# Expert rows of a mixture-of-experts layer: DMA transposes in place of TensorE transposes

## What was changed

The transposes on TensorE (`rows_t`) and the copies on VectorE (`rows_e`) are gone with their semaphores and their PSUM banks. The sync engine instead issues two DMA transposes for each expert, each of half its rows, from the table in DRAM to `xgt`. They wait for the first layer of the expert before the previous one to be done with this place of `xgt`. The plain load of the rows shrinks to the last four words of each, the weights and numbers.

```diff
@@ m_sp
+                wait(sp, "f1d", NQ * (n - 1))
+                for hf in range(2):
+                    wait(sp, f"xtd{hf}", 16 * n)
+                    r0 = n * CAP + hf * HALF
+                    sp.dma_start(xgt[:, place, :, hf * HALF:(hf + 1) * HALF], xg_d[r0:r0 + HALF, 0:D].bitcast(F16),
+                                 transpose=True).then_inc(S[f"xtd{hf}"], 16)
                 wait(sp, "xld", 32 * n)
-                wait(sp, "gtp", NX * (n - 1))
                 wait(sp, "sel", 4 * (n - 1))
-                sp.dma_start(xg[:, place, 0:FB, :], xg_d[bass.ds(n * CAP, FB * P), :].rearrange("(b p) n -> p b n", p=P)).then_inc(S["xld"], 16)
-                sp.dma_start(xg[0:CAP - FB * P, place, FB, :], xg_d[bass.ds(n * CAP + FB * P, CAP - FB * P), :]).then_inc(S["xld"], 16)
+                sp.dma_start(xg[:, place, 0:FB, :], xg_d[n * CAP:n * CAP + FB * P, D:ROW].rearrange("(b p) n -> p b n", p=P)).then_inc(S["xld"], 16)
+                sp.dma_start(xg[0:CAP - FB * P, place, FB, :], xg_d[n * CAP + FB * P:(n + 1) * CAP, D:ROW]).then_inc(S["xld"], 16)
@@ m_pe
-            def rows_t(q):
-
-                if q == 0:
-                    wait(pe, "xld", 32 * (t + 2))
-                wait(pe, "gte", NX * (t + 1) + q - 1)
-                for b in range(2 * q, min(2 * q + 2, NB)):
-                    for c in range(3):
-                        o = xtb[q % 2][:, ((b % 2) * 3 + c) * P:((b % 2) * 3 + c) * P + BLK[b]]
-                        mm = pe.transpose(o, xg[0:BLK[b], 1 - par, b, c * DH:(c + 1) * DH].bitcast(F16), ident[0:BLK[b], 0:BLK[b]])
-                mm.then_inc(S["gtp"], 1)
-
             if one:
                 wait(pe, "w1hd", 3 * (t + 1))
                 wait(pe, "w1ld", 2 * (t + 1))
-                wait(pe, "gte", NX * (t + 1))
             for q in range(NQ):
                 if one:
                     hf, m = divmod(q, 6)
+                    if m == 0:
+                        wait(pe, f"xtd{hf}", 16 * (t + 1))
@@
-                if prep and PREP0 <= q < PREP0 + NX:
-                    rows_t(q - PREP0)
@@ m_dve
-            def rows_e(q):
-                wait(v, "gtp", NX * (t + 1) + q + 1)
-                for b in range(2 * q, min(2 * q + 2, NB)):
-                    i = v.tensor_copy(xgt[:, 1 - par, :, b * P:b * P + BLK[b]],
-                                      xtb[q % 2][:, (b % 2) * 3 * P:((b % 2) * 3 + 3) * P].rearrange("p (c n) -> p c n", c=3)[:, :, 0:BLK[b]])
-                i.then_inc(S["gte"], 1)
...
-            if prep and not one:
-                for q in range(NX):
-                    rows_e(q)
...
-                if prep and one and PREP0 <= q < PREP0 + NX:
-                    rows_e(q - PREP0)
@@ build
-        xg = sb("xg", [P, 2, NB, ROW], I32)
+        xg = sb("xg", [P, 2, NB, ROW - D], I32)
```

More of the change, by code:

```diff
@@ L584, in build @@
         S = {n: sem(n) for n in names}
-        names = "mchain w1d w2d b2d xld sel gtp gte w1hd w1ld w2hd w2ld f1d gld hhd hld f2d b2h b2l y2d add".split()
+        names = "mchain w1d w2d b2d xld sel xtd0 xtd1 w1hd w1ld w2hd w2ld f1d gld hhd hld f2d b2h b2l y2d add".split()
         S.update({n: sem("m_" + n) for n in names})
@@ L1861, in choose @@
                 x_ = xg[:, par]
-                wt = [x_[:, :, WC + z].bitcast(F32) for z in range(2)]
+                wt = [x_[:, :, WC - D + z].bitcast(F32) for z in range(2)]
                 fixed(v)
@@ L1866, in choose @@
                     for z, op in ((0, ALU.is_equal), (1, ALU.not_equal)):
-                        ch.done(v.scalar_tensor_tensor(wsel[r, par, z, b], x_[r, b, EC].bitcast(F32), iota8[r, bass.ds(t, 1)],
+                        ch.done(v.scalar_tensor_tensor(wsel[r, par, z, b], x_[r, b, EC - D].bitcast(F32), iota8[r, bass.ds(t, 1)],
                                                        wt[z][r, b], op, ALU.mult))
-                    v.tensor_copy(tok[r, par, b, 0], x_[r, b, TC]).then_inc(S["sel"], 1)
+                    v.tensor_copy(tok[r, par, b, 0], x_[r, b, TC - D]).then_inc(S["sel"], 1)
                 ch.here(v)
@@ L1938, in build @@
         f2b = [po[:, :], ptp[0][:, :].bitcast(F32)]
-        xtb = [b[:, :].bitcast(F16) for b in sps]
-        NX = (NB + 1) // 2
         F2AT = {0: (1, 3), 2: (1, 4), 3: (1, 5), 5: (1, 6), 9: (0, 0), 10: (0, 1), 11: (0, 2)}
-        PREP0 = 7
         def run(f, last=TAIL):
```

## The program it belongs to

```python
h = tok(x)                                  # patches of 32 images -> 16 tokens each, LayerNorm, linear
h = concatenate([h, txt], axis=1)           # 32 x 144 tokens of 192
h = h + attn(layernorm(h))                  # 12 heads of 64, causal
h = h + moe(layernorm(h))

def moe(x):                                 # E=8 experts, K=2, D=192, H=768
    capacity = int(B * S / E * 1.5)
    probs = softmax(x @ Wr)
    topk_p, topk_i = top_k(probs, 2)        # renormalised; positions past the capacity are dropped
    ...
    hidden = gelu(einsum('bsd,edh->bseh', x, w1) + b1)
    expert_out = einsum('bseh,ehd->bsed', hidden, w2) + b2
    return einsum('bse,bsed->bsd', cw, expert_out)
```

## Baseline

| what | value |
|---|---|
| time, median of 3 | 808.25 us |
| profiled execution | 806.84 us, its span 804.9 us |
| TensorE (PE) busy | 703.8 us, 87% of the span |
| VectorE (DVE) busy | 625.0 us, 78% |
| ScalarE (ACT) busy | 561.7 us, 70% |
| GpSimd (POOL) busy | 508.7 us, 63% |
| 618.0 to 641.5 us, one step | PE 23.31 us, DVE 15.62, ACT 17.24, granted TensorE clock 1.00, DMA share 0.68 |
| 641.5 to 665.0 us, the next | PE 23.32 us, DVE 15.24, ACT 16.77, clock 1.00, DMA share 0.62 |
| 598.0 to 602.0 us | no engine busy, clock 0.50 |
| 602.0 to 606.0 us | PE 2.75 us, clock 0.50 |
| 606.0 to 611.0 us | PE 5.00 us, clock 0.58 |

### One profiled run, no edit

One profiled execution on the slowest core, in us unless ns is written; L12 is line 12 of the kernel. 1 busy time (PEld: TensorE's weight loads), 2 busy tenths in 40 slices (PEclk: granted clock), 3 DMA queues, 4 the chain that ended last, 5 costly groups with the idle time before them and its releaser, 6 DMA issues. The chain is left out here.

```text
span 804.9 us, 24497 instructions
## 1 busy us (share of the span) xinstructions
PE 703.8 (87%) x9107; PEld 583.3 (72%) x9107; DVE 625.0 (78%) x1812; ACT 561.7 (70%) x1347; POOL 508.7 (63%) x612
## 2 busy tenths in 40 slices
PE   3699489999999999999999999887309999999994
PEld 3599357888888888788888887765206777777774
DVE  6883268899999999999999999997355656666751
ACT  1877158888788888787887878864136766767760
POOL 7846525666677788778887787866630554445455
PEclk9899699999999999999999999998658999999998
DMA  8954113442333433434343445832117655665233
GB/s 282 237 143 91 49 61 110 81 77 55 57 85 78 95 72 73 90 76 97 61 92 76 91 108 101 156 64 56 43 37 217 128 107 124 151 147 97 29 35 35
DMA packets 153479, 77.71 MB, mean 97 GB/s; under 512 B 104494, under 2 KB 147995, under 8 KB 153104
## 3 DMA queue, kind: packets, MB, share of 16 engines
q1 hardware_dynamic: 142096, 65.40, 35.4%
q0 software_dynamic: 11264, 10.74, 8.2%
HBM read 39.60 MB, written 24.15 MB: 79 GB/s over the span
## 5 line engine op out<-in xcount | busy, mean ns | idle before, releaser
L1913 POOL DMA_INDIRECT out<-y,tok x56 | 90.8, 1621 | 112.3 <-DVE y L1881 94.0
L1571 POOL TENSOR_TENSOR pl<-p,ph 128x384 f16<-128x384 f32 x144 | 130.9, 916 | 47.0 <-ACT ph L1421 45.4
L1403 ACT ACTIVATE p<-sps,nm 128x144 f32<-128x144 f32 (+1 forms) x432 | 126.8, 388 | 22.7 <-DVE nm L904 16.1
L686 PE MATMUL pj<-xt,wqkvh 128*128 128x256 f16 x648 | 108.4, 277 | 8.6 <-DVE qk L942 7.0
L1892 DVE TENSOR_TENSOR h<-g,h 128x432 f16<-128x432 f32 x96 | 58.4, 609 | 69.3 <-ACT h L1843 69.0
L1620 POOL DMA_INDIRECT xg_d<-rows,sli x64 | 66.1, 1034 | 43.1 <-DVE sli L1225 32.7
L914 DVE COPY pt<-ptp 128x896 f16<-128x896 f16 (+1 forms) x144 | 85.8, 604 | 1.8 <-PE ptp L748 0.9
L904 DVE TENSOR_REDUCE nm<-sps 128x3 f32<-128x432 f32 (+1 forms) x144 | 81.8, 589 | 6.7 <-PE sps L732 6.6
L1386 ACT ACTIVATE qk<-pj 128x512 f16<-128x512 f32 x108 | 64.2, 618 | 29.1 <-PE pj L686 29.1
L686 PE MATMUL pj<-xt,wqkvl 128*128 128x256 f16 x432 | 83.7, 276 | 0.0
L942 DVE SCALAR_TENSOR_TENSOR qk<-pj,qk 128x512 f16<-128x512 f32 x108 | 72.1, 681 | 14.6 <-ACT qk L1386 14.2
(11 more groups left out here) (247 smaller groups left out, 2279.2 us busy)
## 6 DMA issues: line engine op xcount, KB each, us to landing
stage<-in_L_ffn_w SPq DMA_DIRECT2D x16, 384.0 KB, 6.2
xg_d<-zbuf SPq DMA_DIRECT2D x8, 588.0 KB, 6.0
xg<-xg_d SPq DMA_DIRECT2D x8, 588.0 KB, 4.2
stage<-in_L_ffn_w SPq DMA_DIRECT2D x8, 576.0 KB, 6.5
out<-h SPq DMA_DIRECT2D x36, 96.0 KB
vi<-vimg_d SPq DMA_DIRECT2D x192, 16.2 KB
hin<-in_txt SPq DMA_DIRECT2D x16, 192.0 KB, 2.8
hres<-in_txt SPq DMA_DIRECT2D x16, 192.0 KB, 2.9
```

Source lines behind the costliest of these rows:

```text
L686: mm = pe.matmul(bank[:, t * 256:(t + 1) * 256], (wqkvh, wqkvl)[w][:, b, c:c + P], xt[:, q, e, :], start=i == 0, stop=i == 4)
L1403: i = a.activation(p32[:, u % 2, r, lo:SEQ], sps[u % 2][:, r * SEQ + lo:(r + 1) * SEQ], ACT.Exp, bias=nm[:, u % 2, r:r + 1])
L1571: g.tensor_tensor(pl[:, u % 2, :, :], p32[:, u % 2, :, IT:SEQ], ph[:, u % 2, :, :], ALU.subtract).then_inc(S["pll"], 1)
L1913: g.indirect_dma_start(out, bass.IndirectOffsetOnAxis(ap=tok[0:n, 1 - par, u, :], axis=0), y2[0:n, 1 - par, u, :], None, compute_op=ALU.ad ...
```

## Expected

TensorE was taken to bound the expert loop, busy 23.3 of each 23.5 us step. Gains of 3.5 us in the steps and 2 us at the start summed to 5.5 us, giving 802.8 us, range 799.5 to 805.5.

## Measured

Faster: a run takes 1.2% less time than it did.

| | before | after |
|---|---|---|
| time, median of 4 | 808.1 us (807.89 to 808.97) | 798.8 us (796.85 to 800.0) |
| ratio, 95% interval | | 0.9881 (0.9859 to 0.9902) |
| profiled execution, its span | 806.84 us, 804.9 us | 798.39 us, 796.4 us |
| PE busy | 703.8 us | 694.5 us |
| DVE busy | 625.0 us | 610.6 us |

The change is 9.3 us faster, by the interval between 7.9 and 11.4; 802.8 us was predicted, and the range ended at 799.5.

The account below looks back on a forecast made before the run.

Parts of the forecast that it names:

- the start would be worth 2 us: First expert's exposed preparation: first product 3.5 us earlier, partly spent at half clock, ScalarE starting earlier too; 2 us counted.
- the 4.1 us assumed: First expert's first half of 324 KB: lands like attention's 384 KB transposes, median 4.1 us, so product begins near 602.2.
- what the steps gain: Seven steps: nine transposes of turns 9 and 10 on the path, 0.5 us a step, 3.5 us; other twelve hidden.
- the transposes land in time: Later experts' DMA transposes: issued a whole step before use, so some 19 us of slack cover them.
- The rival: Expert's two DMA transposes taking 30 us: TensorE waits 6.5 us more a step, 26 at start; about 880; slower 0.08.

## Looking back

### Why the prediction was too small

**The main cause of the outcome.** The change takes off two things of about equal size. The first expert's rows stand ready about 4 us sooner, and the whole kernel behind them moves forward by that: with the first expert alone moved to DMA transposes the kernel took 803.85 us in place of 807.78. And each later step lasts 23.07 us in place of 23.54: with experts 1 to 7 alone moved it took 803.8 us in place of 807.78. Together that is 7.9 us, and a repeat of the full change measured 7.9 us (799.28 beside 807.17 us).

**The step that failed: that the start would be worth 2 us.** It was worth 4.1 to 4.5 us. The prediction found that the first product would begin 3.5 us sooner and then took 1.5 us off, since TensorE would spend the time won at half clock. The product began 4.1 us sooner (3.67 us after the read's issue in place of 7.75), as the first half of the rows landed 3.5 us after its issue and not after the 4.1 us assumed. And nothing of that was lost before the second-layer product in turn 9 of this first step (a step has twelve turns of five first-layer products each): from the first product to there it took 11.56 us in place of 11.95.

The deduction was wrong for two reasons. First, the time won wasn't time at half clock. The clock rose 2.7 us after the first product in the changed kernel and 4.4 us after it in the kernel before, and in the span's time at 603.6 us in place of 610.2: it came earlier as the products did. In all five traces with the first expert's rows by DMA and no TensorE work ahead of them it rose between 603.3 and 607.2 us. Second, ScalarE's pace hides a part of the half clock. In the changed kernel ScalarE needs 1.1 us a turn without a gap from its first GELU on, and TensorE at full clock 0.91 us, so TensorE catches up what it lost, except for the first turn, for which ScalarE has to wait. With the clock raised before the first product, by TensorE work in the idle stretch, the 11.56 us became 10.68, so half clock cost 0.9 us. In one kernel whose clock rose only 5.9 us after the first product they became 12.01, with TensorE never waiting, so 3.2 us more of half clock cost 0.45 us. In the kernel before, too, TensorE ran through these 11.95 us without a wait; its longer half clock and its twelve transposes in turns 7 and 8 carried it 0.4 us beyond the 11.56.

What the prediction had assumed can be estimated from these figures. If the clock had risen at 610.2 us as before, TensorE would have had 9.25 us of half clock behind a first product at 600.95, and ten turns of 0.91 us plus half of 9.25 us make 13.7 us, 2.2 us more than measured; the start would then have been worth some 2.3 us. That is close to the 2 us of the sum, but no run held the clock down for so long.

**Rightly foreseen: what the steps gain.** The prediction said that of 21 TensorE transposes a step the nine of turns 9 and 10 are on the path and the twelve of turns 7 and 8 are not, since TensorE waits there for `y`, VectorE's scaled result of the second layer, and priced it at 0.5 us a step, 3.5 us in all. The steps became 0.47 us shorter, and from turn 9 of the first step to the end the profiled execution gained 3.3 us. The wait for `y` grew from 0.18 to 0.86 us. Twelve transposes put back in turns 7 and 8 left the steps at 23.07 us; put back in turns 9 and 10 they made them 23.74 us. Only the first of the seven steps is an exception, which has no `y` to wait for: there the twelve cost 0.28 us on top of ScalarE's pace (11.84 us in place of 11.56), which the prediction didn't count.

**Rightly foreseen: the transposes land in time.** An expert's half of 324 KB landed a median of 4.5 us after its issue (3.8 to 5.6), while it had a step of 23 us, and TensorE waited for one only at the start. The rival, that reading DRAM rows of 784 bytes would make the transposes far slower (30 us an expert), didn't come. The Trainium skill, in Advanced Engine Details and Errata, X-Bar Transpose (TRN2), says that transposing DMAs are as fast as regular ones. In time to landing the traces agree: the plain read of 588 KB in the kernel before landed a median of 4.2 us after its issue, the plain loads of 384 KB of weights in the kernel after 5.6 us. Against the read of 588 KB the transpose moved only 324 KB in 4.5 us, so per byte it was slower; other transfers ran beside both, and no run here compares the two alone.

**What is left of the 9.3 us.** In the first measurement the change was worth 9.3 us (7.9 to 11.4), in the repeat 7.9 (6.8 to 10.1), so the two agree within their intervals, and that the two parts alone also make 7.9 is closer than their intervals can promise. The traces say where the rest arises. From the issue of the first expert's read to the end it took 206.88 us before, and 199.12 and 199.33 us in the two traces of the change: 7.8 and 7.6 us less. The read itself was issued anywhere from 596.19 to 598.98 us in seven profiled executions with the same code ahead of it (599.79 in the one with TensorE work in the idle stretch), so a scatter of more than 1.4 us arises before anything that was changed; its cause stays open. The same holds for the range. 7.8 us off the 808.25 us of the kernel before would be 800.5 us, inside the range; that the first measurement, 798.8 us, lay below it took the start's mis-sized term and that scatter together. The repeat, 799.28 us, is under it as well, on a chip on which the kernel before took 1.1 us less.

### What to carry to other kernels

When a serial start gets shorter, find the engine that paces the stretch behind it: if that engine starts sooner by the whole gain, the whole gain arrives, and a slow clock on another engine costs only its first item, as long as that engine can catch up afterwards (here it did after 2.7 us of half clock and didn't after 5.9 us). Don't assume that the clock rises at the same moment as before when the work ahead of it moves. When work is taken from the busiest engine, ask for each piece of it whether the engine waits for another one shortly behind; there the wait grows by what was saved. Putting the same dummy work back in one place and then in another shows such a difference in one pair of runs.

### What the runs showed of the hardware

- The granted clock of TensorE rose from half (1.2 GHz) to full (2.4 GHz) after quite different times. Where products ran one upon the other from TensorE's first instruction, 2.7 us after it in the changed kernel and in its repeat, 2.9 us with the first expert alone by DMA, 3.4 us with the twelve transposes in turns 7 and 8, and 5.9 us with them in turns 9 and 10, though these kernels are alike up to there. Where 21 short transposes with waits and a gap of 0.78 us came first, 7.8 us in the kernel before and about 8.7 us in the one with experts 1 to 7 by DMA. The Trainium skill, in TensorE: Matmul & The Clock Gate, section "Wait — 56ns, not 53.3ns?", says that matmuls start N / 1.2 GHz apart at half clock and N / 2.4 GHz plus some 2.5 ns at full clock, from which 360 and 182.5 ns can be estimated for N = 432. The traces agree: 0.36 and 0.18 us.
- A DMA transpose of 324 KB held the sync engine's queue for 1.26 to 1.98 us (median 1.37), against 0.38 us for a plain load of 588 KB in the kernel before. The tile's rows in the kernel after:

```profile
L1779 SPq DMA_TRANSPOSE xgt<-xg_d x16: 1263/1369/1983, 597.3 to 734.4; - x16
...
DMA to landing us min/median/max: 3.8/4.5/5.6
```
